# First attention pair: normalisation in four single tiles, two lower parts ahead of the maxima, one GpSimd part ahead of the probabilities' part

### What does this kernel compute?

```python
x = x + 0.5 * ffn0(layernorm(x))
x = x + attn0(layernorm(x))        # here
x = x + 0.5 * ffn0(layernorm(x))
x = x + 0.5 * moe(layernorm(x))
x = x + retention(layernorm(x))
x = x + 0.5 * moe(layernorm(x))

def attn0(x):                      # B, S, D = 2, 1024, 256
    q, k, v = split(einsum('bsd,od->bso', x, w_qkv))   # 16 heads of 128
    q, k = rope(q), rope(k)
    attn = softmax(einsum('bqhd,bkhd->bhqk', q, k) / sqrt(128))
    return einsum('bso,do->bsd', einsum('bhqk,bkhd->bqhd', attn, v), w_out)
```

### Which lines change?

The four normalised tiles, before in one run at the end of slot 2 of the first pair, are issued one by one: at the end of slot 2, ahead of the side parts of slots 3 and 4, and at the end of slot 5. Two more second parts on VectorE (the lower part of `ln` 3, the lower part of `v` 1,0) are issued ahead of the maximum of their slot, as one was already in slot 8. In the last slot of the first pair, GpSimd makes the lower part of a projection (`rope_lo`) ahead of the probabilities' (`probs_lo`) instead of behind it.

```diff
--- before.py
+++ after.py
@@ -383,6 +383,8 @@
         14: [Side("qk", 1, 3, 6, ("qk", 1, 2)), Side("op", 0, 1, 7, ("v", 1, 1))],
         15: [Side("qk", 1, 4, 7, ("op", 0, 1))]}
 
+    AHEAD = {8: SIDES["first"][7][0], 10: SIDES["first"][9][0], 11: SIDES["first"][10][1]}
+
     SIDES["second"] = {**SIDES["odd"],
         0: [Side("qk", 0, 5, 6, ("qk", 0, 3)), Side(*op2, 7, ("qk", 0, 4))]}
 
@@ -399,6 +401,7 @@
         8: [Side(*op6, 6, op4)], 9: [Side(*op7, 7, op5)]})
     TAIL = 10
 
+    XN_TILES, XN_AHEAD = {2: (0,), 5: (3,)}, {3: (1,), 4: (2,)}
     LN_SIDE = {"first": (1, 1), "last": (0, 2), "tail": (0, 2)}
     NP = B * PAIRS
 
@@ -774,6 +777,9 @@
                             c = (lambda sig, i, d=side.d: of(sig, i, d))
                             pool.wait_ge(rope_sum.sem, c(rope_sum, side.i - 1))
                             rope_sine(side.i, c)
+                    if body == "first" and s == SLOTS - 1:
+                        for side in sides_of(s - 3):
+                            rope_lo(side.i, lambda sig, i, d=side.d: of(sig, i, d))
                     if s:
                         probs_lo(s - 1, 0)
                     elif has_before(body):
@@ -781,7 +787,7 @@
                     if has_slots(body):
                         if s == 1 and body == "first":
                             rope_lo(3, of)
-                        for side in sides_of(s - 3):
+                        for side in sides_of(s - 3) if body != "first" or s < SLOTS - 1 else []:
                             rope_lo(side.i, lambda sig, i, d=side.d: of(sig, i, d))
                     if body == "last" and s == 8:
                         rsqrt_ln(0, 2, 0)
@@ -1611,8 +1617,8 @@
                             ln_statistics(of_x, 2, t)
 
                 for s in range(SLOTS if has_slots(body) else TAIL):
-                    if body == "first" and s == 8:
-                        second_part(SIDES[body][7][0])
+                    if body == "first" and s in AHEAD:
+                        second_part(AHEAD[s])
                     if has_slots(body):
                         maximum(s)
                     if body == "first" and s == 0:
@@ -1622,14 +1628,16 @@
                         rope_add(3, bank[5], of)
                     if body == "tail" and block_done(s, body):
                         out_lo(*block_done(s, body))
+                    if body == "first" and s in XN_AHEAD:
+                        ln_normalise(1, 1, 1, XN_AHEAD[s])
                     for side in SIDES[body][s - 1] if s else SIDES[body_of(base - 1)][SLOTS - 1] if has_before(body) else []:
-                        if body == "first" and s == 8 and side.name == "ln":
+                        if body == "first" and s in AHEAD and side == AHEAD[s]:
                             continue
                         second_part(side if s else side._replace(d=side.d - 1))
                     if body != "tail" and block_done(s, body):
                         out_lo(*block_done(s, body))
-                    if body == "first" and s == 2:
-                        ln_normalise(1, 1, 1)
+                    if body == "first" and s in XN_TILES:
+                        ln_normalise(1, 1, 1, XN_TILES[s])
                     if s % 4 == 1:
                         if s == 1 and has_before(body):
                             sum_inverse(BLOCKS - 1, -1)
```

### Where does the old version spend its time?

How to read it: one execution, slowest core, us unless ns; L and a number is a source line. 1 busy time by engine, 2 the same in 40 slices (tenths; PEclk the granted TensorE clock), 3 DMA queues, 4 the chain that set the end, 5 groups by cost and what they waited for, 6 DMA issues and landing times.

```text
span 1707.8 us, 26800 instructions
## 1 busy us (share of the span) xinstructions
PE 1641.3 (96%) x9355; PEld 966.9 (57%) x9355; DVE 1254.5 (73%) x2407; ACT 1228.0 (72%) x1919; POOL 1131.9 (66%) x749
## 2 busy tenths in 40 slices
PE   4998999999999999999999999998999999999998
PEld 2565445555555555555555555554566566786565
DVE  7878667777777777777777777776787778877676
ACT  7866888888888888888888888884654443444432
POOL 1775778878878878878888888883763223662222
PEclk9998999999999999999999999999999999999999
DMA  8012777788788688788788787785001210001001
GB/s 293 1 50 62 124 132 143 129 153 161 126 152 162 126 151 160 130 153 162 126 153 153 125 145 146 130 141 99 1 2 59 64 42 1 1 2 30 27 10 50
DMA packets 580508, 174.05 MB, mean 102 GB/s; under 512 B 543243, under 2 KB 579350, under 8 KB 580246
## 3 DMA queue, kind: packets, MB, share of 16 engines
q1 hardware_dynamic: 580374, 172.33, 52.0%
HBM read 35.94 MB, written 2.10 MB: 22 GB/s over the span
## 4 chain that ended last, share of the span: by engine, by line
PE 78%; DVE 6%; ACT 2%; issue 1%; POOL 1%; SPq 0%; DMA 0%; DVEq 0%; POOLq 0%; ACTq 0%
PE banks L1913 24%; PE banks L1914 24%; PE banks L1915 24%; PE banks L1988 1%; PE banks L1989 1%; DVE X L1754 1%; DVE mo_h L1741 1%; PE banks L2025 1%; DVE nmax L1569 1%; PE banks L2026 1%; PE banks L1923 1%; PE banks L2080 1%; PE banks L2242 0%; DVE x L1270 0%; POOL Pl L761 0%
## 5 line engine op out<-in xcount | busy, mean ns | idle before, releaser
L761 POOL TENSOR_TENSOR Pl<-Pm,Ph 128x1024 f16<-128x1024 f32 x256 | 546.7, 2136 | 49.2 <-ACT Ph L1022 48.3
L1012 ACT ACTIVATE Pm<-banks,nbias,s_scale 128x1024 f32<-128x1024 f32 x256 | 308.1, 1204 | 124.6 <-DVE nbias L1571 124.6
L1569 DVE TENSOR_REDUCE nmax<-banks 128x1 f32<-128x1024 f32 x256 | 312.7, 1221 | 105.8 <-PE banks L1915 104.6
L1022 ACT ACTIVATE Ph<-Pm 128x1024 f16<-128x1024 f32 x256 | 268.4, 1048 | 1.3
L740 POOL TENSOR_TENSOR rp_b<-rp_s,rope 128x512 f32<-128x512 f32 x128 | 162.8, 1272 | 140.6 <-ACT rp_s L989 140.5
L1608 DVE SCALAR_TENSOR_TENSOR X<-banks,rinv,X 128x256 f32<-128x256 f32 x256 | 112.7, 479 | 156.7 <-PE banks L1915 156.7
L814 POOL TENSOR_TENSOR mT_lo<-mo_h,mT_hi 128x512 f16<-128x512 f32 x72 | 83.8, 1164 | 214.1 <-ACT mT_hi L1125 213.8
L1913 PE MATMUL banks<-QK_hi 128*128 128x512 f16 x512 | 196.1, 383 | 2.7 <-POOL QK_lo L747 1.9
L1913 PE MATMUL banks<-PT_hi,V_hi 128*128 128x512 f16 x512 | 194.8, 381 | 3.8 <-DMA PT_lo<-Pl 3.8
L1914 PE MATMUL banks<-QK_lo,QK_hi 128*128 128x512 f16 x512 | 194.8, 380 | 0.0
L1915 PE MATMUL banks<-PT_hi,V_lo 128*128 128x512 f16 x512 | 194.7, 380 | 0.0
(11 more groups left out here) (251 smaller groups left out, 4143.3 us busy)
## 6 DMA issues: line engine op xcount, KB each, us to landing
moe_raw<-in_L_ffn_W SPq DMA_DIRECT2D x72, 128.0 KB, 2.3
w_all<-in_L_attn_w_qkv SPq DMA_DIRECT2D x3, 2048.0 KB, 15.8
a_raw<-in_L_attn_w_qkv SPq DMA_DIRECT2D x24, 256.0 KB, 3.1
PT_hi<-Ph SPq DMA_TRANSPOSE x256, 3.4
PT_lo<-Pl SPq DMA_TRANSPOSE x256, 3.4
raw_gu<-in_L_ffn_w_gate_up SPq DMA_DIRECT2D x2, 1024.0 KB, 7.1
X<-in_L_attn_x SPq DMA_DIRECT2D x2, 1024.0 KB, 12.7
o_raw<-in_L_attn_w_out SPq DMA_DIRECT2D x8, 256.0 KB, 3.4
```

The source lines that it names most:

```text
L761: nc.gpsimd.tensor_tensor(Pl[:, z % 4, :], Pm[:, k, :], Ph[:, z % 4, :], ALU.subtract).then_inc(pl_done.sem, 1)
L1012: nc.scalar.activation(Pm[:, k, :], two_banks[z % 2][:], ACT.Exp, bias=nbias[:, z:z + 1], scale=s_scale[:], accum_out=rsum[:, z:z + 1]).th ...
L1022: nc.scalar.activation(Ph[:, z % 4, :], Pm[:, (base * SLOTS + z) % 3, :], copy).then_inc(ph_done.sem, 1)
L1569: nc.vector.tensor_reduce(nmax[:, z:z + 1], two_banks[z % 2][:], AX, ALU.max, negate=True).then_inc(max_done.sem, 1)
```

### What were the times without the change?

| | before |
|---|---|
| median of 3 runs | 1708.14 us (1707.77 to 1708.39) |
| the profiled execution: its own time, its span | 1709.58 us, 1707.8 us |
| granted TensorE clock, mean | 0.995 |
| busy: TensorE | 1641.3 us (96%) |
| busy: VectorE | 1254.5 us (73%) |
| busy: ScalarE | 1228.0 us (72%) |
| busy: GpSimd | 1131.9 us (66%) |
| chain that ended last, by engine | TensorE 78%, VectorE 6%, ScalarE 2% |

### What happened to the run time?

New time over old: 0.996, so close to no change.

| | before | after |
|---|---|---|
| median | 1708.14 us (6 runs, 1707.5 to 1709.42) | 1701.97 us (6 runs, 1700.9 to 1703.72) |
| ratio | | 0.996, 95% interval 0.995 to 0.997 |
| span of the profiled execution | 1707.8 us | 1701.9 us |

The kernel is 6.2 us (0.36%) faster; 1702.4 us was forecast. Where the slots stand in time is read off VectorE's maxima, the reductions over a slot's scores, one for each slot. (The profiled executions differ by up to 1.7 us ahead of that point, where nothing was changed, so bare start times don't compare.)

The account below looks back on a forecast made before the run. The prediction took TensorE to bound the attention and summed 1.7 + 2.5 + 1.6 = 5.8 us off 1708.14, so 1702.4 us, range 1699.8 to 1705.8.

Parts of the forecast that it names:

- The normalisation: First pair: one tile ahead of slot 3's maximum, a second ahead of the rotation, frees TensorE's bank earlier; 1.7 us credited.
- Tiles at 1.1 us each: First pair: four XN tiles hold VectorE for 4.38 us; the bank should come free two tiles (2.2 us) earlier.
- The lower parts: First pair, slots 10 and 11: TensorE's waits for lower part x and V_lo mostly go; 2.5 of 3.2 us credited.
- its two doubts: Slot 10's maximum slips if ScalarE's upper part comes late; in slot 11 most, not all, of V_lo's 2.26 us goes.
- The last slot: First pair's last slot: QK_lo done some 2 to 3 us earlier, Pl at most 1 us later; 1.6 us credited.
- The other side: First pair: ScalarE becomes the limit, gaps only move to other slots, Pl's 1 us delay adds: 1709 us; slower 0.04.

### Why was the prediction right?

The main cause of the 6.2 us is that TensorE, which limits the attention, waits less in four places of the first pair, where other engines did their work in an order that it did not need: in three of them the wait is gone, in the first it is shorter. VectorE's maxima, one for each slot and counted from the first one of the pair, show it: the first maximum of the second pair comes 5.65 us earlier in the profile after than before, and that lead is still 5.6 us at the last of 256 slots. The forecast said 5.8 us off (1702.4 us; 1708.14 less 5.8 is 1702.3), 1701.97 us was measured, and its mechanism held. Its three terms were 1.7, 2.5 and 1.6 us; the profile has 1.28, 2.36 and 2.02. That the sum came so near is in part luck, as the first term was too high by about what the last was too low.

**The normalisation: 1.7 us said, 1.28 us in the profile.** The forecast had the four normalised tiles hold VectorE ahead of a maximum and of the rotation (rp_q, the step on a projection that frees TensorE's bank), and capped the gain at the 1.70 us that ScalarE waited for that maximum. ScalarE's exponentials of slot 3 did start 1.8 us earlier (164.25 to 161.21 us, less the 1.24 us by which the pair started earlier). But the next rotation then waited longer for GpSimd's part of it, rp_b (1.57 us, 0.73 before), and half a microsecond was given back. Timeline of all engines after, 163 to 167 us:

```profile
163.46 1.20 POOL L750 TENSOR_TENSOR QK_lo<-rp_q,QK_hi 128x512 f16<-128x512 f32 x1
...
164.63 1.26 POOL L743 TENSOR_TENSOR rp_b<-rp_s,rope 128x512 f32<-128x512 f32 x1
...
166.02 0.69 DVE L1563 TENSOR_TENSOR rp_q<-banks,rp_b 128x512 f32<-128x512 f32 x1 [1.57 <-POOL rp_b L743]
...
166.77 0.66 PE L1931 MATMUL banks<-ident,XN 128*128 128x128 f32 x4 [2.76 <-DVE rp_q L1563]
```

rp_q needs two results of GpSimd (rp_b is its input, and QK_lo, the lower part of an earlier projection, reads the buffer that it overwrites), and GpSimd comes to them only behind a Pl, the lower part of a slot's exponentials; rp_q waits 1.57 us for them, and TensorE 2.76 us for rp_q. What the forecast missed is that ScalarE is not the only cap: GpSimd stood right behind it. With this part alone the kernel took 1706.9 us against 1708.5.

The two gaps after the change, 1.28 and 2.76 us, are together longer than the one of 3.69 us in the profile before, and still time was won. In the profile before, TensorE ran at half clock from 164 to 171 us and so came late to the second rotation; with only the lower parts moved, the clock was 1.00 there and TensorE waited 3.69 and 1.46 us. So at full clock 5.15 us of waiting became 4.04 us, and of the lead of 1.28 us some 1.0 is the order and 0.3 the clock.

**Tiles at 1.1 us each.** The forecast reckoned two tiles at 2.2 us, a quarter of 4.38 us each. The bank came free 2.4 us earlier (165.65 to 162.00, less 1.24), so the size was near, but a tile has no such price: the four took 0.40 to 2.21 us. With the same four tiles, again one behind the other, computed by an operation whose second operand lies in PSUM, each took 0.48 us and the kernel 1706.3 us against 1708.4. What the long ones wait for is GpSimd: in the kernel before the second tile starts just after a Pl starts and ends just after it ends (timelines of GpSimd and of VectorE, before):

```profile
158.88 2.18 POOL L761 TENSOR_TENSOR Pl<-Pm,Ph 128x1024 f16<-128x1024 f32 x1
```
```profile
159.00 2.21 DVE L1264 TENSOR_SCALAR XN<-X,mean,rstd 128x256 f32<-128x256 f32 x1
```

The Trainium skill (SBUF — State Buffer, Who interferes with whom) says that a `tensor_scalar` in a two-port mode, which uses the SBUF ports that VectorE shares with GpSimd, and a GpSimd instruction shut each other out for a whole instruction; the traces agree, with 0.40 us for the shortest tile and 2.21 us for the one beside that Pl of 2.18 us.

**The lower parts: 2.5 us said, 2.36 us in the profile** (lead from 1.28 at slot 9 to 3.64 at slot 13), and 2.35 us with them alone, where the kernel took 1705.8 us against 1708.5. The forecast took TensorE's waits of 0.96 us for a lower part x and 2.26 us for V_lo as nearly all to be won, if VectorE made both ahead of the maxima, and its two doubts show: in slot 10 VectorE waited 0.38 us for ScalarE's part of x and the maximum came 0.9 us late, and of the 3.22 us of waits 0.91 us came back as a wait for oT_lo, a lower part of the output weights, which VectorE makes behind the maximum of slot 12.

**The last slot: 1.6 us said, 2.02 us in the profile,** and 2.02 us with this part alone. The forecast had TensorE's wait of 1.86 us for QK_lo fall away once GpSimd makes QK_lo ahead of Pl, and charged up to 1 us for Pl. QK_lo needs nothing from Pl. GpSimd was at rp_b until 212.38 us, so QK_lo could start only 0.26 us before Pl did, not the microsecond that the forecast read from the rows; and so Pl, which would have come 4.87 us earlier with the rest of its slot, came 4.06 us earlier (212.64 to 208.58), so 0.8 us late; no wait of TensorE for it shows. This is the term that was set too low. (With this part alone the kernel took 1707.2 us against 1708.5; the interval, 0 to 3.1 us, holds both sizes.)

**The other side.** The forecast's strongest case against it, that ScalarE becomes the limit and the gaps only move, came true in small: the two gaps of the normalisation shrank only from 5.15 to 4.04 us, with GpSimd as the limit and not ScalarE.

**What was not forecast: the clock.** Behind a gap of TensorE the granted clock is sometimes at half for some microseconds. Behind the first gap it cost about 0.3 us in the profile before: with idle matmuls put into that gap the clock was 1.00 and the pair 0.3 us shorter. Behind the wait of 2.26 us for V_lo it cost 1.68 us in each of the three profiles that show it; in the profile before it did not happen, and in the one after the wait is gone. With the three long gaps filled with idle matmuls and no wait removed, the kernel took 1706.9 us against 1708.4 (ratio 0.999, 0.9981 to 0.9999). So of the 5.65 us in the profile some 5.35 are waits and about 0.3 clock, and in the timed runs about a microsecond more may be clock that is no longer lost. The timed runs have only one mean clock each, over the whole run. Of the 53 runs of the kernel before that the experiments were compared with, the five at a clock of 0.998 or 0.999 took 1706.1 to 1707.2 us and the others, at 0.992 to 0.996, 1707.5 to 1712.3; the two runs after the change at 0.998 or 0.999 took 1700.9 and 1702.5 us. So most of the gain stays where little clock is lost on either side (medians 4.6 us apart, from few runs). Where in the kernel a timed run loses its clock is open, since each kernel was traced once.

The parts add: alone they gave 1.6, 2.7 and 1.3 us, 5.6 together, against 6.2 us for all (each uncertain by about 1.5 us). In the profile 1.28, 2.36 and 2.02 us make 5.66 of 5.65.

### What carries over to other kernels?

Where one engine is full for hundreds of slots, look at the few slots that are different, the first round above all: list what the full engine waited for there, and issue what it waits for ahead of what it does not need, on every engine that handles it. Check for each freed gap which engine's order stands next, as GpSimd's did here, since that sets how much of the gap comes back. And read the cost of a short operation on VectorE from several of its executions: a mean can be mostly waiting for GpSimd.

### What did the runs show of the hardware?

A VectorE `tensor_scalar` of 128x256 float32 between SBUF tiles took from 0.40 to 2.21 us beside a busy GpSimd, and a `scalar_tensor_tensor` of the same tile with one operand in PSUM 0.48 us each of four times. The granted clock of TensorE was at half (1.2 of 2.4 GHz) behind a wait of 2.26 us in three of five profiled executions and not in the other two, and in those three the pair lost 1.68 us. Behind a wait of 3.7 us it was at half in two of three, for about 7 and 3.5 us in all, and behind one of 2.7 to 2.8 us in one of three. With idle matmuls in the gaps it was 1.00, in one profile for each of the two kernels that had them.
